# Activations kept in PSUM, weight sums made earlier and stored, block sums moved to VectorE, a normalisation moved to ScalarE

**Profile.** One profiled execution on the slowest core, in us unless ns is written; L12 is line 12 of the kernel. 1 busy time (PEld: TensorE's weight loads), 2 busy tenths in 40 slices (PEclk: granted clock), 3 DMA queues, 4 the chain that ended last, 5 costly groups with the idle time before them and its releaser, 6 DMA issues.

```text
span 1577.6 us, 19644 instructions; the slowest of 8 cores (1567.5 to 1577.6 us)
## 1 busy us (share of the span) xinstructions
PE 1429.0 (91%) x6528; PEld 641.7 (41%) x6528; DVE 935.4 (59%) x1125; ACT 309.8 (20%) x514; POOL 470.2 (30%) x367
## 2 busy tenths in 40 slices
PE   7999999999999949999999999999857887878776
PEld 2444444444444414444444444444323333333332
DVE  0114323334434587777776767776687768677774
ACT  1133222222221113322333223322200000000000
POOL 5001010011012450322331123321684535445350
PEclk9999999999999969999999999999968989999998
DMA  9938555598567821413222222223932434243331
GB/s 143 169 73 174 134 120 116 108 126 206 127 133 168 153 67 41 95 42 79 68 68 67 58 63 68 71 70 88 198 148 95 163 131 173 108 172 143 143 141 54
DMA packets 131362, 180.07 MB, mean 114 GB/s; under 512 B 74432, under 2 KB 99008, under 8 KB 128192
## 3 DMA queue, kind: packets, MB, share of 16 engines
q1 hardware_dynamic: 115712, 134.76, 28.8%
q0 software_dynamic: 15552, 44.05, 17.8%
HBM read 130.02 MB, written 67.11 MB: 125 GB/s over the span
## 4 chain that ended last, share of the span: by engine, by line
PE 83%; issue 6%; DVE 5%; DMA 4%; POOL 1%; DVEq 0%; POOLq 0%; SPq 0%
PE PS L297 35%; PE PS L357 18%; PE PS L271 7%; PE PS L256 7%; PE PS L230 6%; PE PS L240 6%; PE PS L215 3%; DMA wd<-wdt 2%; DVE hb L588 1%; DMA wk<-wkt 1%; DMA ybf<-xr 1%; DMA ET<-E 1%; DVE xd L610 1%; DVE xd L614 1%; DVE xd L612 1%
## 5 line engine op out<-in xcount | busy, mean ns | idle before, releaser
L692 POOL TENSOR_SCALAR ve<-mv 128x1 f32<-128x1 f32 x64 | 14.1, 221 | 615.7 <-DVE mv L471 615.7
L357 PE MATMUL PS<-wds,hb 128*128 128x512 bf16 x384 | 115.1, 471 | 68.7 <-DVE xd L614 68.7
L509 DVE TENSOR_REDUCE nmax<-PS 128x1 f32<-128x128 f32 (+15 forms) x32 | 41.3, 1291 | 178.2 <-PE PS L256 178.2
L271 PE MATMUL PS<-v,ET 128*128 128x512 bf16 x544 | 123.9, 382 | 6.5 <-DVE xr L484 3.4
L256 PE MATMUL PS<-xT,qT 128*128 128x512 bf16 (+3 forms) x640 | 124.7, 347 | 0.0
L230 PE MATMUL PS<-xT,A 128*128 128x512 bf16 x512 | 115.3, 380 | 1.1 <-DVE B L460 1.1
L297 PE MATMUL PS<-ra,ws 128*128 128x512 bf16 x384 | 100.4, 385 | 17.0 <-DVE tmp L533 16.9
L240 PE MATMUL PS<-B,xT 128*128 128x512 bf16 x512 | 115.7, 379 | 0.0
L297 PE MATMUL PS<-ys,ws 128*128 128x512 bf16 x384 | 91.9, 381 | 22.0 <-DVE tmp L563 22.0
L357 PEld LDWEIGHTS PS<-wds,hb 128*128 128x128 bf16 x384 | 43.6, 116 | 140.0 <-issue 115.5
L297 PE MATMUL PS<-rb,ws 128*128 128x512 bf16 x384 | 100.4, 385 | 0.0
(11 more groups left out here) (106 smaller groups left out, 2223.6 us busy)
## 6 DMA issues: line engine op xcount, KB each, us to landing
hdram<-hst SPq DMA_DIRECT2D x48, 512.0 KB, 2.9
hb<-hdram SPq DMA_DIRECT2D x16, 1536.0 KB, 7.4
xr<-x SPq DMA_DIRECT2D x32, 512.0 KB, 3.9
ydram<-xr SPq DMA_DIRECT2D x32, 512.0 KB, 3.3
xd<-ydram SPq DMA_DIRECT2D x32, 512.0 KB, 7.5
out<-xd SPq DMA_DIRECT2D x32, 512.0 KB, 3.0
xT<-xt POOLq DMA_DIRECT2D x8, 1024.0 KB, 31.7
ybf<-xr POOLq DMA_DIRECT2D x32, 256.0 KB, 5.0
```

The source lines that it names most:

```text
L271: mm = e.matmul(bank(6 + h), ET[u % NE][:, k, :], V[(s * NT + k) % NV][:, h * 512:(h + 1) * 512], start=k == 0, stop=k == t)
L357: mm = e.matmul(out, a[:, hc, :], w[hc // 4][:, hc % 4, :], start=start and hc == 0, stop=hc == 11, skip_group_check=not start)
L509: e.reduce_max(nmax[:, u % 4:u % 4 + 1], PS[:, 0:(u % NT + 1) * P], axis=AX.X, negate=True).then_inc(dve_nmax, 1)
```

**Old kernel.**

| what | value |
|---|---|
| time before, median of 3 runs | 1576.37 us (1573.42 to 1704.04) |
| the profiled execution's own time | 1579.17 us |
| span of its slowest core, on which the trace is read | 1577.6 us |
| TensorE busy over the span | 1429.0 us (91%) |
| VectorE busy | 935.4 us (59%) |
| GpSimd busy | 470.2 us (30%) |
| ScalarE busy | 309.8 us (20%) |
| mean of a normalise on VectorE: first norm, second norm (both 128x1024 f32) | 814 ns, 1988 ns |
| mean of the two sums of hidden activations on VectorE (128x1536 bf16) | 2393 ns, 3654 ns |
| mean of VectorE's operations on one PSUM bank, of its row statistics (128x512 f32) | about 680 ns, 690 ns |
| a sum of 128x1024 bf16 on GpSimd in the gate/up loop | 2.12 to 2.57 us |
| issue to landing, median: gate/up weights of 512 KB | 6.0 and 8.8 us |
| issue to landing, median: down weights of 512 KB (12, in two bursts) | 19.4 us |
| issue to landing, median: hidden activations of 1536 KB | 7.4 us |

**Reference program.**

```python
def attn(x):                       # causal, one head of width 1024
    q, k, v = x @ Wq, x @ Wk, x @ Wv
    return softmax(mask(q @ k.T) / 32) @ v @ Wo

def ffn(x):                        # weights are integers times 1/127
    g, u = x @ wg.T, x @ wu.T      # 1024 -> 3072, twice
    return (silu(g) * u) @ wd.T    # 3072 -> 1024

x = layernorm(x + attn(x))         # (x - mean) / sqrt(var + 1e-5)
x = layernorm(x + ffn(x))
```

**Modification.** The last two of the four Silu results of an iteration are written over the PSUM banks `gr` and `ur` rather than to SBUF, and VectorE's products read them there; a bank is free for the next use two operations of VectorE later than the reads of `gr` and `ur` were before. The activations' sums of row quarter 3 move from VectorE to GpSimd, behind those of quarter 2. In six of the passes of the gate/up loop, GpSimd loads two slices of the down weights, makes their five sums and stores all seven parts to a DRAM tensor; the synchronising engine's queue loads the 21 tiles back in the last four iterations. The five sums of hidden activations of a block are all made on VectorE, two in the middle of the block before and three at its end. The second norm's last step becomes an activation with scale and bias on ScalarE, with the bias made by GpSimd. TensorE waits for each sum of the gate/up weights by itself rather than for all five.

```diff
-    wdt_d = nc.dram_tensor("wdt", [2, 2, 3, P, 4, 512], I32, kind="ExternalInput")
+    wdt_d = nc.dram_tensor("wdt", [12, P, 4, 512], I32, kind="ExternalInput")
     out_d = nc.dram_tensor("out", [SEQ_PER_CORE, S, D], F32, kind="ExternalOutput")
     y_dram = nc.dram_tensor("ydram", [SEQ_PER_CORE * S, D], F32, kind="Internal")
     ybf_dram = nc.dram_tensor("ybf", [SEQ_PER_CORE * S, D], BF16, kind="Internal")
 
+    wdx_dram = nc.dram_tensor("wdx", [12, P, 7, 512], BF16, kind="Internal")
...
-    tmp = [at(f"tmp{i}", o * KB, [P, 512], F32) for i, o in enumerate([42, 44, *range(54, 78, 2), 158, 160])]
-    Tg, Cg, Tu, Cu, s11, s12, s21, s22 = [tmp[2 * i:2 * i + 2] for i in range(8)]
+    tmp = [at(f"tmp{i}", o * KB, [P, 512], F32) for i, o in enumerate([42, 44, 158, 160, *range(54, 70, 2)])]
+    Tg, Cg, Tu, Cu, s12, s21 = [tmp[2 * i:2 * i + 2] for i in range(6)]
+    wst = at("wst", 70 * KB, [P, 7, 512], BF16)
...
+    wd_all = (wd12, wd21, wds0, wd22, wd11, wds21, wds12)
+    wd_place = (1, 2, 6, 3, 0, 5, 4)
...
-            if it == ITS.index((hp, 0)):
-                e.wait_ge(pool_w, hp + 1)
+            def w_ready(n):
+                if tp == 0:
+                    e.wait_ge(pool_w, 5 * hp + n)
+
+            if tp == 0:
+                e.wait_ge(w_in[b], 32 * (hp // 2 + 1))
             if hp == 0:
-                if tp == 2:
-                    e.wait_ge(pool_yc, 1)
+                if tp < 2:
+                    e.wait_ge(dve_yc, tp + 1)
                 else:
-                    e.wait_ge(dve_yc, min(tp, 2) + 1)
+                    e.wait_ge(pool_yc, tp - 1)
             if it == 0:
                 e.wait_ge(act_exp, NU)
                 e.wait_ge(act_proj, v_index(NU - 1, 1) + 1)
             if it == 1:
                 e.wait_ge(dve_res, NU)
             if it >= 2:
-                e.wait_ge(dve_g, M - 2 * G_DVE + 3)
+                e.wait_ge(dve_g, M - 2 * G_DVE + 10)
...
+            w_ready(1)
...
+            w_ready(5)
...
-                    if blk == 0 and hc % 4 == 0 and ready is not None:
-                        e.wait_ge(ready[0], ready[1] + hc // 4 + 1)
+                    if blk == 0 and hc % 4 == 0:
+                        e.wait_ge(wd_in[wd_all.index(w)], 16 * (hc // 4 + 1))
...
-            e.activation(s11[k][:], Cg[k][:], AF.Silu, scale=DEQ).then_inc(act_g, 1)
+            e.activation(gr, Cg[k][:], AF.Silu, scale=DEQ).then_inc(act_g, 1)
             e.wait_ge(dve_g, it * G_DVE + 8)
-            e.activation(s22[k][:], Tg[k][:], AF.Silu, scale=DEQ).then_inc(act_g, 1)
+            e.activation(ur, Tg[k][:], AF.Silu, scale=DEQ).then_inc(act_g, 1)
         for blk in range(NBLK):
             e.wait_ge(pe_dn, blk * D_MM + 1)
             if blk >= 2:
                 e.wait_ge(dve_d, (blk - 2) * D_DVE + 4)
             e.copy(dT[blk % 2][:], bank(3 * (blk % 2))).then_inc(act_d, 1)
+            for v in (2 * blk, 2 * blk + 1):
+                r = xd[v % 4]
+                e.wait_ge(pool_shift, v + 1)
+                e.activation(r[:], r[:], AF.Identity, bias=shift[:, v % 2:v % 2 + 1],
+                             scale=rstd[:, v % 2:v % 2 + 1]).then_inc(act_nrm, 1)
...
-            e.tensor_tensor(h[:, 0:2, 0, :], two(Cu[k][:]), two(s11[k][:]), ALU.mult).then_inc(dve_g, 1)
+            e.tensor_tensor(h[:, 0:2, 0, :], two(Cu[k][:]), two(gr), ALU.mult).then_inc(dve_g, 1)
...
             gate_up(it)
-            if 1 <= it <= 3:
-                for op in ((0, 1), (2, 3), (4,))[it - 1]:
-                    y_sum(3, op)
-            if it == NIT - 2:
-                e.wait_ge(wd_in[3], 48)
-                e.wait_ge(wd_in[2], 48)
-                for i in range(3):
-                    e.tensor_tensor(wds21[i][:], wd21[i][:], wd22[i][:], ALU.add).then_inc(dve_wd, 1)
-        e.wait_ge(wd_in[0], 48)
-        for i in range(3):
-            e.tensor_tensor(wd21[i][:], wd21[i][:], wd11[i][:], ALU.subtract).then_inc(dve_wd, 1)
...
+        def h_sums(blk, ops):
+            h, (h0, h1, h2) = hb[blk % 3], hs[blk % 3]
+            a11, a21, a12, a22 = h[:, 0:12, 0:P], h[:, 0:12, P:256], h[:, 12:24, 0:P], h[:, 12:24, P:256]
+            for op in ops:
+                if op == 0:
+                    e.wait_ge(hb_in[blk % 3], 16 * (blk // 3 + 1))
+                    if blk >= 3:
+                        e.wait_ge(pe_dn, (blk - 3) * D_MM + 5)
+                    e.tensor_tensor(h0[:], a11, a22, ALU.add).then_inc(dve_hs, 1)
+                elif op == 1:
+                    e.tensor_tensor(h1[:], a11, a12, ALU.add).then_inc(dve_hs, 1)
+                elif op == 2:
+                    e.tensor_tensor(h2[:], a21, a22, ALU.add).then_inc(dve_hs, 1)
+                elif op == 3:
+                    e.tensor_tensor(a12, a22, a12, ALU.subtract).then_inc(dve_hs, 1)
+                else:
+                    e.tensor_tensor(a21, a11, a21, ALU.subtract).then_inc(dve_hs, 1)
...
             e.tensor_tensor(T[:], q, T[:], ALU.add).then_inc(dve_d, 1)
+            if blk + 1 < NBLK:
+                h_sums(blk + 1, (0, 1))
             e.wait_ge(pe_dn, M + 3)
             e.wait_ge(dve_d, M0 + 1)
             e.tensor_tensor(T[:], r, T[:], ALU.add).then_inc(dve_d, 1)
-            if blk + 1 < NBLK:
-                h_sums(blk + 1)
...
-            normalise(xa, NU + va)
+            aggregate(va)
             e.wait_ge(pe_dn, M + 7)
             e.scalar_tensor_tensor(xb[:, hi], q, -K, xb[:, hi], ALU.mult, ALU.add).then_inc(dve_d, 1)
             e.wait_ge(dve_d, M0 + 8)
             row_stats(xb, vb % 2, 1).then_inc(dve_st, 1)
-            normalise(xb, NU + vb)
-
-        h_sums(0)
+            aggregate(vb)
...
+        def aggregate(v):
+            sl = v % 2
+            e.wait_ge(dve_st, NU + v + 1)
+            if v >= 2:
+                e.wait_ge(pool_shift, v - 1)
+            e.bn_aggr(mv[:, sl, :], stats[:, sl, :, :].rearrange("p a c -> p (a c)")).then_inc(dve_mv, 1)
...
+        def y_sums(tp):
+            a, b, (t0, t1, t2) = ra[tp], rb[tp], ys[tp]
+            e.wait_ge(yt_in[tp], 128)
+            e.tensor_tensor(t2[:], a[:, 4:8, :], b[:, 4:8, :], ALU.add)
+            e.tensor_tensor(t0[:], a[:, 0:4, :], b[:, 4:8, :], ALU.add)
+            e.tensor_tensor(t1[:], a[:, 0:4, :], b[:, 0:4, :], ALU.add)
+            e.tensor_tensor(a[:, 4:8, :], a[:, 4:8, :], a[:, 0:4, :], ALU.subtract)
+            e.tensor_tensor(b[:, 0:4, :], b[:, 0:4, :], b[:, 4:8, :], ALU.subtract).then_inc(pool_yc, 1)
+
+        def wd_sums(n):
+
+            if n >= 1:
+                e.wait_ge(wst_out, 16 * n)
+            e.dma_start(out=wst[:, 0:4, :], in_=wdt_d.ap()[n]).then_inc(wst_in, 16)
+            e.wait_ge(wst_in, 16 * (n + 1))
+            e.tensor_tensor(wst[:, 4, :], wst[:, 0, :], wst[:, 1, :], ALU.add)
+            e.tensor_tensor(wst[:, 5, :], wst[:, 2, :], wst[:, 3, :], ALU.add)
+            e.tensor_tensor(wst[:, 6, :], wst[:, 0, :], wst[:, 3, :], ALU.add)
+            e.tensor_tensor(wst[:, 1, :], wst[:, 1, :], wst[:, 3, :], ALU.subtract)
+            e.tensor_tensor(wst[:, 2, :], wst[:, 2, :], wst[:, 0, :], ALU.subtract).then_inc(pool_ws, 1)
+            e.wait_ge(pool_ws, n + 1)
+            e.dma_start(out=wdx_dram.ap()[n], in_=wst[:]).then_inc(wst_out, 16)
...
+        y_sums(2)
+        y_sums(3)
         for hp in range(2, NHP):
             last = max(it for it in range(NIT) if ITS[it][0] == hp - 2)
             e.wait_ge(pe_gu, (last + 1) * G_MM)
             load_w(hp)
             for op in range(5):
                 w_sum(hp, op)
...
+            if hp < 8:
+                wd_sums(2 * hp - 4)
+                wd_sums(2 * hp - 3)
...
+        def norm_shift(v):
+            sl = v % 2
+            e.wait_ge(dve_mv, NU + v + 1)
+            if v >= 2:
+                e.wait_ge(act_nrm, v - 1)
+            else:
+                e.wait_ge(dve_nrm, NU)
+            e.tensor_scalar_add(ve[:, sl:sl + 1], mv[:, sl, 1:2], EPS).then_inc(pool_ve, 1)
+            e.wait_ge(pool_ve, NU + v + 1)
+            e.tensor_tensor(rstd[:, sl:sl + 1], ve[:, sl:sl + 1], mhalf[:], ALU.pow).then_inc(pool_rstd, 1)
+            e.wait_ge(pool_rstd, NU + v + 1)
+            e.tensor_scalar(shift[:, sl:sl + 1], mv[:, sl, 0:1], rstd[:, sl:sl + 1], -1.0,
+                            ALU.mult, ALU.mult).then_inc(pool_shift, 1)
+
+        for v in range(NU):
+            norm_shift(v)
...
+        def load_wd(k):
+            c, n = divmod(k, 3)
+            e.wait_ge(wst_out, 16 * 12)
+            e.dma_start(out=wd_all[c][n][:], in_=wdx_dram.ap()[4 * n:4 * n + 4, :, wd_place[c], :]
+                        .rearrange("h p d -> p h d")).then_inc(wd_in[c], 16)
...
+            if it >= NIT - 5 and it < NIT - 1:
+                e.wait_ge(pe_gu, (it + 1) * G_MM)
+                for k in range(*((0, 5), (5, 12), (12, 19), (19, 21))[it - (NIT - 5)]):
+                    load_wd(k)
             if it == NIT - 2:
-                e.wait_ge(pe_gu, (NIT - 1) * G_MM)
```

(114 more changed lines are left out.)

**Forecast.** TensorE was taken to bound gate/up; in down it waited for VectorE at a lower clock. 1576 - 99 (down) - 52 (three waits, lost clock) + 18 (new transfer and GpSimd waits) = 1443 us, range 1415 to 1485.

**Effect.** New time over old: 0.922, so faster.

| | median | range | runs |
|---|---|---|---|
| before | 1575.57 us | 1573.42 to 1704.04 | 4 |
| after | 1452.9 us | 1450.28 to 1520.63 | 4 |

The ratio is 0.922, with a 95% interval of 0.9197 to 0.9243: 122.7 us less.

What follows compares the result with a forecast made beforehand.

Steps and rivals of the forecast that it cites:

- Down, 99 us forecast: In down, all five sums on VectorE and no normalises there bring a block from 24.5 to 18.3 us, saving 99 us.
- The normalisations: In down, both normalises leave VectorE, part of its falling to some 13.5 us a block; no separate saving given.
- The start of gate/up, 21.7 us: At gate/up's start, the 21.7 us wait on a product held 25.11 us by GpSimd's sums goes with Silu in PSUM.
- The weight sums at the end of gate/up, 16.7 and 8.8 us: TensorE's waits of 16.7 and 8.8 us for the weight sums go too.
- the forecast wait for the stored weights and the first activations: In gate/up's last 48 us, 10.5 MB of weights, then 1.5 MB of activations need near 60 us: about 13 us wait.
- The 5 us of lost clock: About 5 us of lost clock, added to the three removed waits to make 52 us saved.
- GpSimd's pass, 5 us forecast: In gate/up, load and sums (21 us) plus two down-weight rounds (31) exceed a 48.3 us pass; TensorE waits about 5 us.
- Slower, if each round's load landed after 19.4 us: In gate/up, loads that late make an 83 us pass and near 1640 us total; slower by over 2% given 0.02.

**Why the prediction was right.**

It forecast 1443 us, in a range of 1415 to 1485, and 0.95 for faster by over 2%. The kernel went from 1575.57 to 1452.9 us. The main cause of the gain is that VectorE is no longer held up by GpSimd in the down stage: with three sums of each block put back on GpSimd, and nothing else, the kernel took 1517.8 us, 64.9 us of the 122.7, and TensorE's waits in down were for VectorE and none for GpSimd; with sums added on GpSimd that nobody waits for, it took 1537.6 us.

- **Down, 99 us forecast.** The step was that two block sums of VectorE last 2.4 and 3.7 us while GpSimd works and 0.94 us when it does not, that VectorE's update of the residual, for which TensorE waits once a block, stands behind them, and that with all five sums on VectorE it needs 13.5 us of a block's 18.1. It held. VectorE is busy 12.5 us of a block (68.97 us in 100), and the block went from 24.5 to 18.1 us (18.3 forecast), 16 of them 102 us; from gate/up's last matmul to down's, with the waits for loads and weight sums, it is 97.7 us. A block sum now takes 0.95 us each time. The time came back as the wait and, beside it, as clock: 343 matmuls in 100 us at a granted clock of 0.91 became 465 at 1.00, since TensorE no longer stands still once a block. The Trainium skill's page "SBUF — State Buffer", section "Who interferes with whom", states that a VectorE instruction with two inputs in SBUF contends with a GpSimd instruction that reads SBUF. The traces agree on which ones are held: products and sums with both inputs in SBUF are, those with one input in PSUM never (0.69 us throughout), row statistics neither (0.69 us before and after).
- **The normalisations.** The prediction counted them as work taken off VectorE and did not price them apart. With them alone put back the kernel took 1459.4 us, 6.5 us more, of which TensorE's waits for VectorE are 3.6. They cost more before (1.99 us on average) because one in most blocks met GpSimd's first sum and was held until it ended; in the kernel before:

```profile
1202.55 3.09 POOL L760 TENSOR_TENSOR hs<-hb 128x1536 bf16<-128x1536 bf16 x1
1202.70 3.50 DVE L473 TENSOR_SCALAR xd<-xd,mv,rstd 128x1024 f32<-128x1024 f32 x1 [1.27 <-POOL rstd L694]
```

  With GpSimd quiet they take 0.81 us and VectorE has room for them. They have one large input only; the same section of the Trainium skill names `tensor_scalar` among the operations that can take the shared ports, and the trace agrees with these two durations, 3.50 and 0.81 us. While GpSimd makes sums, moving the normalisations should be worth more: with three sums put back and the normalisations on ScalarE a block lasts 22.9 us, against 24.5 in the kernel before. The 1.6 us, 26 over 16 blocks, are an estimate of that from the two traces; it was not tried by itself.
- **The start of gate/up, 21.7 us.** The step was that one product with both inputs in SBUF is held until GpSimd's sums end, and that it goes with the Silu in PSUM. It held, though the change put a further 20 us of sums on GpSimd at that place: TensorE has no wait there. With the Silu back in SBUF the product was held 45.01 us, TensorE waited 41.6 us and the kernel took 1497.8 us. So in the new kernel this part is worth 44.9 us, twice the wait that it removed, because it also allows the longer run of sums on GpSimd.
- **The weight sums at the end of gate/up, 16.7 and 8.8 us.** Both waits are gone. In their place stands the forecast wait for the stored weights and the first activations: 11.8 us against 13, with 277 GB/s moved there at a DMA share of 0.89. The 5 us of lost clock that the forecast added to the three old waits do not show: gate/up came out 22.3 us shorter, about its two old waits (21.7 and 16.7 us) less the new ones of 16.3, beside which the clock falls too (0.96 from 860 to 1000 us of the span).
- **GpSimd's pass, 5 us forecast, 16.3 us measured.** This is the term that was mis-sized. The forecast took 21 us for load and sums of the gate/up weights and an estimated 31 for two rounds of down weights, 52 us against TensorE's 48.3. Measured over five passes (from one load's issue at 654.35 us to the fifth after it at 926.12) a pass is 54.4 us: 31.4 for the rounds, as estimated, but 23.0 for load and sums. The load now starts right behind a store of 896 KB in the same queue. GpSimd's timeline after the change, the first load (nothing ahead of it) and a later one:

```profile
605.68 0.58 POOL L682 DMA_DIRECT2D wa<-wgu  x1 [16.14 <-PE PS L303]
606.26 0.55 POOL L683 DMA_DIRECT2D wb<-wgu  x1
614.63 2.12 POOL L691 TENSOR_TENSOR ws<-wa,wb 128x1024 bf16<-128x1024 bf16 x1 [7.82 <-DMA wb<-wgu]
...
870.61 0.58 POOL L722 DMA_DIRECT2D wdx<-wst  x1 [0.57 <-PE PS L303]
871.19 0.54 POOL L682 DMA_DIRECT2D wa<-wgu  x1
871.71 0.55 POOL L683 DMA_DIRECT2D wb<-wgu  x1
884.55 2.11 POOL L691 TENSOR_TENSOR ws<-wa,wb 128x1024 bf16<-128x1024 bf16 x1 [12.29 <-DMA wb<-wgu]
```

  GpSimd waits 7.8 us for the first and 12.3 us for the later one; the six loads behind a store wait 10.3 to 13.3 us, the three last ones, with no store ahead, 8.1 to 9.8. Two us a pass over five passes are some 10 of the 11.3 us that the forecast lacked. That the store ahead is the reason was read from this, not tried. TensorE meets it where it begins a new pair of hidden tiles:

```profile
884.65 1.86 PE L303 MATMUL PS<-rb,wa 128*128 128x512 bf16 x4 [6.78 <-DMA wb<-wgu]
```

  The wait differs from core to core (2.1 to 16.3 us), and the slowest core, which is the metric, is the one with the longest. The forecast took one core for all.
- **Slower, if each round's load landed after 19.4 us.** It did not: median 6.4 us, with no more than a store beside it in the queue; the 19.4 us belonged to bursts of five and seven loads.

Taken one at a time, the parts undone cost 64.9 us (block sums), 44.9 us (Silu) and 6.5 us (normalisation). They need not add up to 122.7: each is priced with the others in place. The weights' sums were not undone by themselves.

**What to carry to other kernels.**

Before moving work between VectorE and GpSimd to balance them, look whether VectorE's operations last longer while GpSimd runs: here three sums of each block given to GpSimd cost the kernel 65 us, though VectorE had less to do. An operation that must run beside GpSimd can be given one of its two inputs in PSUM: none such was held here (0.69 us at most). And a stream that works ahead in a loop has to be priced with what its own transfers put in front of its next load, on the slowest core, since a pass only a few us longer than the loop's is paid again in every pass.

**What was not expected of the hardware.**

An operation of VectorE that is held need not get in at the end of the GpSimd operation that runs when it is issued. In the down stage VectorE's block sums did get in, after one sum of GpSimd each (1.9 to 3.8 us in place of 0.95 with three sums put back). At the start of gate/up it stood over 13 operations in a row, 45.01 us, until GpSimd had nothing left (with the Silu in SBUF, on all eight cores of the profiled execution); before the change over 8 of them, 25.11 us. The Trainium skill's page "SBUF — State Buffer" says in its section "Summary: rules for kernel authors" that the second one to issue blocks until the first finishes; here the measurement goes beyond that. What decides between the two was not tried.

GpSimd pays as well when VectorE does get in between: its sum of 128x1536 bf16 takes 3.10 us, and 3.81 us where one of VectorE's preceded it.
